# Routing on VectorE: ranks written in order, seven steps for the deviations, one summed piece of squares, and ScalarE's second exponentials behind two drains

## Chip, cores and metric

One Trainium2 chip, all eight cores, one program on each. The metric is the device time in microseconds of the slowest core. Each core handles one of the eight sequences of 1024 tokens for the dense parts, and all 8192 tokens for the routing, because one expert's rows are gathered over the whole batch.

## What is computed

Each token row of 256 numbers is normalised (LayerNorm); to the input are added a linear attention of the normalised rows and a mixture of experts of them. Cut to what the change touches:

```python
xn = _layernorm(x, axis=-1)
x = x + attn(xn, q, k, log_decay, norm_weight, o_w) + ffn(xn, w_gate, w1, w2, w3, sw1, sw2, sw3, expert_bias)
# ffn
scores = softmax(xf @ w_gate.T)                       # 8192 x 8
s = (scores + expert_bias).reshape(N, 4, 2)
group_scores = s.sum(-1); top_groups = top_k(group_scores, 2)
masked = where(group kept, s, -inf); topk_idx = top_k(masked, 2)
weights = take_along_axis(scores, topk_idx)
flat_idx = topk_idx.reshape(-1)                       # expert numbers 0..7, used as row numbers
out = shared.at[flat_idx].add(routed_out)             # so only rows 0..7 of the batch get routed work
```

The expert numbers themselves serve as row numbers, so only eight rows get the routed part, one row for each core. It needs the rank of every expert for every token, a count for each expert, and a weighted sum of a gated product over all tokens.

## The kernel before, in words

Five engines run queues written out by hand, and semaphores tie them together; the order of the work on an engine is the order of the source.

*Input.* SP loads the core's own rows (own), then the transposed tokens of all other cores in seven pieces of 1024 tokens (xt), then weights.

*Logits and squares.* For each piece j ScalarE squares the tokens into sq or sq_b (squares, L355), and TensorE multiplies the piece by the gate weights (route_x) and its squares by a column of 1/256 (route_squares, L908), both through route_products (L880): blocks of 32 weight columns, four side by side, 256 tokens each, for both halves k of the 256 input numbers. So a piece has 8 products of x and 8 of squares. They add up in one bank, which ScalarE copies out (copy_logits), and TensorE transposes it (route_transposes, L918). Pieces 0 to 3 are the first batch, 4 to 7 the second. Between these blocks TensorE does the shared expert's first products (up_part, L868), with 128 weight columns and 512 tokens each.

*Routing.* VectorE goes through both batches one after the other. route_stats (L568) takes mean and mean square, subtracts the largest logit and finds the reciprocal deviation from a first guess by three Newton steps of three instructions (L591 to L595). route_scale multiplies; ScalarE takes the exponentials (router_exp, L372); route_scores (L611 to L616), route_groups (L625 to L647) and route_ranks (L667 to L694) compare and add 2-byte ranks, own_part and route_rows (L705 to L711) and row_parts (L715, L717) make each token's place and weight for this core's expert. picked (L694) of both batches is what TensorE counts (L1049), and from counts and places VectorE makes the weight blocks ws (weights, L803 to L814) for four chunks of tokens. TensorE transposes each (weight_transposes, L1078), they are copied back (copy_weights, L819), and TensorE gathers (L1094) and reduces (L1109) with them; ScalarE's Silu (L469) lies between.

*Dense parts.* o_part and d_part (L925) are the output products of attention and of the shared expert, two token tiles a call, four calls each, one bank for each kind. So o_part(1) needs the bank that ScalarE empties in drain_o(0) (L423), and d_part(1) needs drain_d(0) (L428). VectorE adds the drained parts to own (L511, L516), and SP stores own in four parts. The core's routed row has small steps of its own: row_h on GpSimd (L319), row_ht and row_rms on ScalarE (L435, L436), row_rms and row_en on GpSimd (L326 to L330), products L1059 on TensorE; a_parts (L321 and L450) belongs to the experts' first products for that row.

*Order around the change.* ScalarE's queue (L373 on) has row_act, row_up, router_exp(1), drain_o(0), a dummy Silu that loads its table (silu_first), row_ht, row_rms, drain_d(0), drain_o(1). GpSimd's has row_h, a_parts, then row_rms and row_en. ScalarE needs another function table for exponentials than for Silu.

Of the kernel before, what the change touches and what calls it, by code (L numbers as in the profile page):

```python
# [4 lines left out]
P = 128  # L5
CORES = 8
DIM = 256
KC = DIM // P
# [9 lines left out]
E, GRP, HID = 8, 4, 128  # L18
# [15 lines left out]
PIECES = [(at, HALF) for at in range(HALF, TOKENS, HALF)]  # L34
OWN_PARTS = 4
OT = NT * TT // OWN_PARTS
ROW_BUFS = 4
RSQRT_GUESS = 1597463007.0


# [8 lines left out]
def build(nc, x_t, x_own, x_row, small, w_up, w_down, w_o, w1, w2, w3, identity, consts, out_own, out_row):  # L49
# [13 lines left out]
    with ctx:  # L63
        def sb(name, shape, dt=f32):
            return ctx.enter_context(nc.sbuf_tensor(name, shape, dt))

        def sem(name):
            return ctx.enter_context(nc.semaphore(name))
# [57 lines left out]
        power = sb("power", [P, 1])  # L126
        silu_first = sb("silu_first", [P, 1])
        rstd = sb("rstd", [P, NT * TT])
# [99 lines left out]
        o_added, y_ready = sem("o_added"), sem("y_ready")  # L228
        sq_ready = sem("sq_ready")
        x_routed, sq_routed = sem("x_routed"), sem("sq_routed")  # L230
# [53 lines left out]
        def _(pool):  # L284
# [13 lines left out]
            def token_scale(i):  # L298
# [20 lines left out]
            G.tensor_tensor(row_h[:, :], row_act[:, :], row_up[:, :], ALU.mult).then_inc(row_prod, 1)  # L319
            pool.wait_ge(a_step, 3)  # L320
            G.tensor_tensor(a_parts[:, :, 2, :], a_f[:, :].unsqueeze(1).to_broadcast([P, 4, E]),  # L321
                            a_h[:, :].bitcast(f32).unsqueeze(1).to_broadcast([P, 4, E]), ALU.subtract)\
                .then_inc(a_step, 1)

            pool.wait_ge(row_ht_ready, 2)
# [5 lines left out]
                            row_rms[:, :].unsqueeze(1).to_broadcast([P, KC, SLOT]), ALU.mult)\  # L331
                .then_inc(row_en_ready, 1)

        @block.scalar
        def _(act):
# [33 lines left out]
            def router_exp(b):  # L369
                act.wait_ge(scaled, b + 1)  # L370
                at = slice(CT * BATCHES[b][0], CT * BATCHES[b][1])
                A.activation(prob[:, at, :], prob[:, at, :], ACT.Exp).then_inc(exp_ready, 1)  # L372

# [98 lines left out]
        def _(dve):  # L472
# [95 lines left out]
            def route_stats(b):  # L568

                stat = lt[b].rearrange("p (t r) -> p t r", r=SLOT)[:, :, 0:STAT * (tiles_of(b) // CT)]  # L570
                stat = stat.rearrange("p t (a r) -> p a t r", r=STAT)
                mean, square, raw = stat[:, :, :, EO], stat[:, :, :, EO + 1], stat[:, :, :, 0:E]
                x, nx, y, t = of(b, var), of(b, half_var), of(b, tok_rstd), of(b, newton_t)
                dve.wait_ge(lt_ready, b + 1)
                mark(b, V.tensor_copy(by_chunk(b, newton_t), mean))
                after(b)
                mark(b, V.scalar_tensor_tensor(x, t, -1.0, t, ALU.mult, ALU.mult))
                after(b)
                mark(b, V.scalar_tensor_tensor(by_chunk(b, var), by_chunk(b, var), LN_EPS, square, ALU.add, ALU.add))
# [3 lines left out]
                mark(b, V.tensor_scalar(nx, x, -0.5, None, ALU.mult))  # L583
# [6 lines left out]
                for _ in range(3):  # L590
                    mark(b, V.tensor_tensor(t, y, y, ALU.mult))  # L591
                    after(b)
                    mark(b, V.tensor_tensor(t, t, nx, ALU.mult))
                    after(b)
                    mark(b, V.scalar_tensor_tensor(y, t, 1.5, y, ALU.add, ALU.mult))  # L595
                    after(b)
                if b == 0:
                    mark(b, V.memset(tok_rstd[:, 0:OWN_TILES], 1.0))
                    after(b)
# [19 lines left out]
            def route_groups(b):  # L619
# [16 lines left out]
                mark(b, V.tensor_tensor(rk[:, :, 2:4], far[:, 0], far[:, 1], ALU.add))  # L636
                mark(b, V.scalar_tensor_tensor(rk[:, :, 0:2].rearrange("p t i -> p i t"), far[:, :, :, 0], -1.0,
                                               far[:, :, :, 1], ALU.mult, ALU.subtract))
                after(b)
# [10 lines left out]
            def route_ranks(b):  # L650
# [50 lines left out]

            def route_rows(b):
# [4 lines left out]
                V.tensor_tensor(of(b, place), of(b, pos), of(b, own_rank), ALU.add).then_inc(row_ready, 1)  # L707
                chosen = of(b, prob)[:, :, E]
# [75 lines left out]
            own_part(0)  # L784
            route_rows(0)
            row_parts(0)
# [7 lines left out]
            own_part(1)  # L794
            route_rows(1)
            row_parts(1)

# [27 lines left out]
            dve.wait_ge(ends_sb, 1)  # L825
            dve.wait_ge(row_ready, 2 * NB)
            weights(0)
            weights(1)
            dve.wait_ge(res_in, 16)
# [3 lines left out]
            add_d_parts(slice(0, 4))  # L833
            copy_weights(1)
            weights(2)
            add_o_parts(slice(4, 6))
            copy_weights(2)
            weights(3)
            add_d_parts(slice(4, 6))
            copy_weights(3)  # L840
            add_o(3)
# [11 lines left out]
        def _(pe):  # L853
# [54 lines left out]
            def route_squares(j, stop=False):  # L908

                a, h = j // 2, j % 2  # L910
                pe.wait_ge(sq_ready, j)
                route_products(a, [wsq[:, :]] * KC, [sq_of[a][:, k, :] for k in range(KC)], slice(h, h + 1),
                               stop=stop).then_inc(sq_routed, 1)
# [79 lines left out]
            route_x(4, start=True)  # L993
            route_squares(4)
            pe.wait_ge(silu_ready, 1)
            up_part(1, 0, 0)
            route_x(5)
            route_squares(5)
            route_x(6)
            pe.wait_ge(h_ready, 1)  # L1000
            up_part(1, 0, 1)
            route_squares(6)
            route_x(7)
            route_squares(7, stop=True)
            pe.wait_ge(silu_ready, 2)
            up_part(1, 1, 0, [0])
            route_transposes(1)
            up_part(1, 1, 0, [1])
            up_part(1, 1, 1)
# [214 lines left out]
```

## Time and profile before

| | |
|---|---|
| median of 3 runs | 78.39 us (78.39 to 78.71) |
| the profiled execution | 78.31 us |
| its span, slowest core (core 3) | 76.5 us; the other cores 75.4 to 76.3 |
| TensorE busy | 71.2 us, 93% of the span |
| VectorE | 59.2 us, 77% |
| ScalarE | 47.6 us, 62% |
| GpSimd | 9.7 us, 13% |
| mean granted TensorE clock of that core | 1.000 |

The span runs from the first to the last instruction of a core; the time of the execution has some 1.8 us around it. Busy shares tell which engine is full, not which one sets the end: for that one follows the chain of waits, and the idle time in front of an instruction with what ended it. Times in the timelines are microseconds from the span's start.

### The profile page before, as it was taken

To read this page: it belongs to the slowest core of one execution; us is meant where nothing else is said; L and a number is where in the kernel's file an instruction comes from. 1 tells how busy PE (TensorE), PEld (TensorE's weight loads), DVE (VectorE), ACT (ScalarE), POOL (GpSimd) and SP (SyncE) were. 2 spreads that over 40 slices of the span, in tenths; PEclk is the share of its full clock that TensorE was granted. 3 is DMA by queue.
4 is the path that set the end of the run, shared out by engine and by line. 5 is a ranking of instruction groups with operands and counts; after the bars stand their busy time and mean duration, and the time that the engine had idled before them with its cause. 6 is when DMAs were issued, how large, how long until landed. Compare 5 with 4: busy or idle time off the path is not lost.

```text
span 76.5 us, 1901 instructions; the slowest of 8 cores (75.4 to 76.5 us)
## 1 busy us (share of the span) xinstructions
PE 71.2 (93%) x744; PEld 46.1 (60%) x744; DVE 59.2 (77%) x197; ACT 47.6 (62%) x69; POOL 9.7 (13%) x30
## 2 busy tenths in 40 slices
PE   3999896999999999999999999999799999999970
PEld 3999742636553453534453887358486777767750
DVE  2076767899999588699999999999989998982210
ACT  0296655399992959949493759835546644769200
POOL 6017227400000003500000200000700000000000
PEclk9999999999999999999999999999999999999999
DMA  1899999999999899830999894000000024032100
GB/s 13 248 195 276 319 305 276 306 353 351 381 304 347 308 317 349 291 116 11 302 246 296 233 385 173 17 0 0 0 9 4 0 102 172 0 137 107 39 9 1
DMA packets 4681, 13.96 MB, mean 182 GB/s; under 512 B 568, under 2 KB 832, under 8 KB 4544
## 3 DMA queue, kind: packets, MB, share of 16 engines
q1 hardware_dynamic: 4216, 13.63, 55.9%
q10 hardware_dynamic: 456, 0.21, 1.3%
q8 instruction: 6, 0.10, 0.6%
q14 instruction: 3, 0.02, 0.1%
HBM read 12.79 MB, written 1.05 MB: 181 GB/s over the span
## 4 chain that ended last, share of the span: by engine, by line
PE 75%; DMA 10%; POOL 3%; ACT 3%; DVE 2%; SPq 2%; issue 1%; POOLq 0%; DVEq 0%
PE pair L925 18%; PE pair L880 17%; PE pair L868 16%; DMA own<-x_own 10%; PE pair L1109 6%; PE pair L1094 4%; PE pair L1078 3%; PE pair L1036 2%; PE pair L1059 2%; PE pair L948 2%; ACT xn L383 1%; PE pair L859 1%; PE pair L889 1%; PE pair L918 1%; SPq L261 1%
## 5 line engine op out<-in xcount | busy, mean ns | idle before, releaser
L868 PE MATMUL pair<-xnt,wup 128*128 128x512 f32 x32 | 15.9, 611 | 0.0
L469 ACT ACTIVATE xt<-pair 128x1024 f32<-128x1024 f32 (+1 forms) x9 | 8.1, 929 | 3.9 <-PE pair L1094 3.9
L948 PE MATMUL pair<-ones 128*128 128x128 f32 x48 | 8.5, 335 | 1.3 <-DVE ones_b L722 1.3
L948 PEld LDWEIGHTS pair<-ones 128*128 128x128 f32 x48 | 7.6, 243 | 1.5 <-DVE ones_b L722 1.3
L355 ACT ACTIVATE sq_b<-xt 128x2048 f32<-128x2048 f32 x4 | 7.6, 1908 | 1.1 <-DMA xt<-x_t 1.0
L925 PE MATMUL pair<-wdn,xn 128*128 128x256 f32 x32 | 8.1, 392 | 0.0
L925 PE MATMUL pair<-wo,e_sb 128*128 128x256 f32 x32 | 8.0, 389 | 0.0
L868 PEld LDWEIGHTS pair<-xnt,wup 128*128 128x128 f32 x32 | 5.3, 190 | 4.6 <-issue 4.3
L880 PE MATMUL pair<-xt,wgx 128*32 128x256 f32 x112 | 7.4, 382 | 0.0
L925 PEld LDWEIGHTS pair<-wdn,xn 128*128 128x128 f32 x32 | 5.7, 189 | 1.7 <-issue 0.8
L925 PEld LDWEIGHTS pair<-wo,e_sb 128*128 128x128 f32 x32 | 5.7, 190 | 1.1 <-ACT xt L423 0.2
L355 ACT ACTIVATE sq<-xt 128x2048 f32<-128x2048 f32 x3 | 5.7, 1909 | 0.8 <-DMA xt<-x_t 0.8
L486 DVE BATCH_NORM_STATS2 stats<-own 128x6 f32<-128x256 f32 x8 | 3.0, 418 | 3.7 <-DMA own<-x_own 3.7
L880 PEld LDWEIGHTS pair<-xt,wgx 128*32 128x32 f32 x112 | 3.3, 109 | 3.4 <-issue 1.5
L1109 PE MATMUL pair<-xt,ws 128*32 128x128 f32 x128 | 4.9, 278 | 0.0
L383 ACT ACTIVATE xn<-own,shift,rstd 128x256 f32<-128x256 f32 x5 | 2.9, 597 | 2.9 <-POOL shift L305 2.9
L880 PE MATMUL pair<-sq_b,wsq 128*32 128x256 f32 x64 | 4.2, 380 | 0.0
L1094 PE MATMUL pair<-a_blk,ws_tr_sb 64*128 64x256 f32 x32 | 3.7, 322 | 0.0
L1109 PEld LDWEIGHTS pair<-xt,ws 128*32 128x32 f32 x128 | 3.1, 109 | 1.1 <-issue 0.3
L859 PE MATMUL pair<-ident,xn 128*128 128x128 f32 x16 | 2.5, 281 | 1.2 <-ACT xn L383 1.2
L317 POOL TENSOR_TENSOR rms<-rms,power 128x8 f32<-128x8 f32 x1 | 1.6, 1633 | 15.7 <-DVE rms L543 15.7
L428 ACT ACTIVATE xt<-pair 128x512 f32<-128x512 f32 x3 | 1.8, 598 | 2.9 <-PE pair L925 2.9
(182 smaller groups left out, 127.6 us busy)
## 6 DMA issues: line engine op xcount, KB each, us to landing
xt<-x_t SPq DMA_DIRECT2D x7, 1024.0 KB, 17.7
xt<-w SPq DMA_DIRECT2D x4, 512.0 KB, 8.2
own<-x_own SPq DMA_DIRECT2D x4, 256.0 KB, 5.8
sq<-w SPq DMA_DIRECT2D x1, 1024.0 KB, 12.7
out_own<-own SPq DMA_DIRECT2D x4, 256.0 KB
wup<-w_up SPq DMA_DIRECT2D x1, 512.0 KB, 7.6
wdn<-w_down SPq DMA_DIRECT2D x1, 256.0 KB, 21.4
wo<-w_o SPq DMA_DIRECT2D x1, 256.0 KB, 18.8
```

What stands on the lines that cost most here:

```text
L355: A.activation(sq_of[a][:, :, h * HALF:h * HALF + HALF], xt[:, :, HALF * j:HALF * j + HALF], ACT.Square).then_inc(sq_ready, 1)
L383: A.activation(xn[:, n, :], own[:, n, :], ACT.Identity, bias=shift[:, n:n + 1], scale=rstd[:, n:n + 1]).then_inc(xn_ready[i], 1)
L469: A.activation(s_rows[:, n % ROW_BUFS, part], z[n % 2][:, part], ACT.Silu).then_inc(row_act_ready, 1)
L486: V.bn_stats(stats[:, t, :], own[:, t, :]).then_inc(stat_step, 1)
L859: last = T.transpose(tp[i // 2][k][:, (at + t) * P:(at + t + 1) * P], xn[:, OT * i + t, k * P:(k + 1) * P], ident)
L868: last = T.matmul(up[i][2 * m + n], wup[:, k, cols], xnt[:, i, k, :], start=(k == 0), stop=(k == KC - 1))
L880: last = T.matmul(to[:, halves, :], w[:, SLOT * slot:SLOT * slot + SLOT], groups[:, c, halves, :], start=(start and j == 0), stop=(stop an ...
L925: last = T.matmul(bank_of[:, t * DIM:(t + 1) * DIM], rows_of(t, k), w[:, k, :], start=(k == 0), stop=(k == KC - 1))
L948: T.matmul(bank[6][:, 0:P], ones[:, :], ones[:, :], start=True, stop=True)
L1078: last = T.transpose(p_wst[:, j * P:(j + 1) * P], ws[:, t:t + 4, :].rearrange("p t r -> p (t r)"), ident)
L1094: last = T.matmul(z[n % 2][:, u * TILE + j * DIM:u * TILE + (j + 1) * DIM], ws_t[q][rows_u, at * P:(at + 1) * P], a_blk[rows_u, :, :].rear ...
L1109: last = T.matmul(p_acc[SLOT * c:SLOT * c + SLOT, :], ws[:, 8 * n + j, :], s_rows[:, n % ROW_BUFS, at * HID:(at + 1) * HID], start=(n == 0 ...
```

## The change

- route_squares(4), the first piece of the second batch: VectorE first adds the two halves of its squares (sum_squares), and TensorE multiplies once, 4 products instead of 8.
- TensorE's second batch is reordered, with the products of squares later.
- The deviation takes a fourth-order step of four instructions and one Newton step, seven in all instead of nine, in units of 3/8; the exponential takes that factor as its scale.
- In route_groups and route_ranks three instructions write their results in the order of memory and read them out of order, where they did it the other way round.
- gate_mul(0, 1) goes behind the first batch's scores.
- Of the second batch, route_places (place) stays where it was; row_w and its parts go behind the first two chunks' weights, which need only the first batch's.
- ScalarE: the second exponentials go behind drain_o(0), a dummy Exp that loads the table, row_ht, row_rms and drain_d(0). The dummy Silu follows them.
- GpSimd: a_parts goes behind row_en.
- VectorE's last additions and copies change places.

```diff
+SUMMED = (4,)
+RSQRT_UNIT = 3.0 / 8.0
 # GpSimd
             G.tensor_tensor(row_h[:, :], row_act[:, :], row_up[:, :], ALU.mult).then_inc(row_prod, 1)
-            pool.wait_ge(a_step, 3)
-            G.tensor_tensor(a_parts[:, :, 2, :], ...).then_inc(a_step, 1)
...
             G.tensor_tensor(row_en[:, :, :], ...).then_inc(row_en_ready, 1)
+            pool.wait_ge(a_step, 3)
+            G.tensor_tensor(a_parts[:, :, 2, :], ...).then_inc(a_step, 1)
 # ScalarE
             A.activation(row_up[:, :], p_s[2 * SLOT:4 * SLOT, :], ACT.Copy).then_inc(row_silu, 1)
-            router_exp(1)
...
             drain_o(0)
-            A.activation(silu_first[:, :], power[:, :], ACT.Silu)
+            A.activation(exp_first[:, :], power[:, :], ACT.Exp)
...
             drain_d(0)
+            router_exp(1)
+            A.activation(silu_first[:, :], power[:, :], ACT.Silu)
             drain_o(1)
 # VectorE
+            def sum_squares(j):
+                dve.wait_ge(sq_ready, j)
+                at = slice(HALF * (j % 2), HALF * (j % 2) + HALF)
+                s = sq_of[j // 2]
+                V.tensor_tensor(s[:, 0, at], s[:, 0, at], s[:, 1, at], ALU.add).then_inc(sq_added, 1)
...
-                mark(b, V.scalar_tensor_tensor(r[:, :, 0:4].rearrange("p t i -> p i t"), by_j[:, :, :, 0], -1.0,
-                                               by_j[:, :, :, 1], ALU.mult, ALU.subtract))
+                mark(b, V.scalar_tensor_tensor(r[:, :, 0:4], by_j[:, :, :, 0].rearrange("p i t -> p t i"), -1.0,
+                                               by_j[:, :, :, 1].rearrange("p i t -> p t i"), ALU.mult, ALU.subtract))
...
-                low = r_pairs[:, :, 0, :].rearrange("p x i -> p i x")
-                mark(b, V.tensor_tensor(low, low, pairs_j, ALU.subtract))
+                low = r_pairs[:, :, 0, :]
+                mark(b, V.tensor_tensor(low, low, pairs_j.rearrange("p i x -> p x i"), ALU.subtract))
...
             read_mean_squares()
+            sum_squares(4)
+            route_scores(0)
             gate_mul(0, 1)
-            route_scores(0)
...
             own_part(1)
-            route_rows(1)
-            row_parts(1)
+            route_places(1)
...
-            dve.wait_ge(row_ready, 2 * NB)
+            dve.wait_ge(row_ready, 3)
             weights(0)
             weights(1)
+            route_rows(1)
+            row_parts(1)
```

ScalarE's queue from the drain of attention's first part on (xt is where parts are drained to, L423 attention, L428 shared expert; prob holds the exponentials). Before, followed back to the second exponentials:

```order
L372 ACTIVATE prob<-prob 128x288
L423 ACTIVATE xt<-pair1,rms 128x256 x2
L433 ACT_TABLE_LOAD
L433 ACTIVATE silu_first<-power 128x1
L435 ACTIVATE row_ht<-pair0 128x64
L436 ACTIVATE row_rms<-pair0 128x1
L428 ACTIVATE xt<-pair1 128x512
```

and now:

```order
L423 ACTIVATE xt<-pair1,rms 128x256 x2
L433 ACT_TABLE_LOAD
L433 ACTIVATE exp_first<-power 128x1
L435 ACTIVATE row_ht<-pair0 128x64
L436 ACTIVATE row_rms<-pair0 128x1
L428 ACTIVATE xt<-pair1 128x512
L373 ACTIVATE prob<-prob 128x288
L439 ACT_TABLE_LOAD
L439 ACTIVATE silu_first<-power 128x1
L423 ACTIVATE xt<-pair1,rms 128x256 x2
```

The exponentials (L372, now L373) moved behind five instructions and a table load; there are as many table loads as before.

TensorE from the second batch's first piece to its transposes (wgx: products of x, wsq: of squares, wup: the shared expert's up_part). Before:

```order
L880 MATMUL pair3<-xt,wgx 32x256 x8
L880 MATMUL pair3<-sq,wsq 32x256 x8
L868 MATMUL pair2<-xnt,wup 128x512 x2
L880 MATMUL pair3<-xt,wgx 32x256 x8
L880 MATMUL pair3<-sq,wsq 32x256 x8
L880 MATMUL pair3<-xt,wgx 32x256 x8
L868 MATMUL pair2<-xnt,wup 128x512 x2
L880 MATMUL pair3<-sq_b,wsq 32x256 x8
L880 MATMUL pair3<-xt,wgx 32x256 x8
L880 MATMUL pair3<-sq_b,wsq 32x256 x8
L868 MATMUL pair3<-xnt,wup 128x512
L918 MATMUL pair0<-ident,l_sb 128x128 x4
```

and now (L903 was L880, L891 was L868, L946 was L918):

```order
L903 MATMUL pair3<-xt,wgx 32x256 x8
L891 MATMUL pair2<-xnt,wup 128x512 x2
L903 MATMUL pair3<-xt,wgx 32x256 x8
L891 MATMUL pair2<-xnt,wup 128x512 x2
L903 MATMUL pair3<-sq,wsq 32x256 x4
L903 MATMUL pair3<-xt,wgx 32x256 x8
L903 MATMUL pair3<-sq,wsq 32x256 x8
L903 MATMUL pair3<-xt,wgx 32x256 x8
L891 MATMUL pair3<-xnt,wup 128x512
L903 MATMUL pair3<-sq_b,wsq 32x256 x16
L891 MATMUL pair3<-xnt,wup 128x512
L946 MATMUL pair0<-ident,l_sb 128x128 x4
```

The squares' products moved back, the first lost half of its eight, and the blocks of 32 and of 128 columns change places four times instead of three.

VectorE between the copies of the weights' transposes (own: the output rows; ws_tr_sb: the copy). Before:

```order
L511 TENSOR_TENSOR own<-own,xt 128x1024
L516 TENSOR_TENSOR own<-own,xt 128x1024
L819 CAST ws_tr_sb<-pair0 128x512
L803 TENSOR_TENSOR past<-place,ends 128x16x8
L808 TENSOR_TENSOR hot<-past 128x128
L810 TENSOR_TENSOR ws<-hot,row_wh 128x32x8
L814 TENSOR_TENSOR ws<-hot,row_wl 128x16x8
L511 TENSOR_TENSOR own<-own,xt 128x512
L819 CAST ws_tr_sb<-pair0 128x512
```

and now:

```order
L513 TENSOR_TENSOR own<-own,xt 128x1024
L839 CAST ws_tr_sb<-pair0 128x512
L823 TENSOR_TENSOR past<-place,ends 128x16x8
L828 TENSOR_TENSOR hot<-past 128x128
L830 TENSOR_TENSOR ws<-hot,row_wh 128x32x8
L834 TENSOR_TENSOR ws<-hot,row_wl 128x16x8
L518 TENSOR_TENSOR own<-own,xt 128x1024
L839 CAST ws_tr_sb<-pair0 128x512
```

The second large addition moved from ahead of the first of these copies to between the two, in the place of a smaller one.

## Rows read from the trace of the kernel before

**Rows 1.** Chain that ended last, TensorE, 26 to 42 us: start, us, what.
```profile
26.58 1.86 PE pair L880 x32
28.44 1.91 PE pair L868 x4
30.36 2.73 PE pair L880 x48
...
39.22 2.58 PE pair L868 x6
```
**Rows 2.** Timeline of TensorE, 42 to 67 us: start, us, engine line operation, count, idle before.
```profile
42.30 1.99 PE L925 MATMUL pair<-wo,e_sb 128*128 128x256 f32 x8
...
44.77 1.99 PE L925 MATMUL pair<-wdn,xn 128*128 128x256 f32 x8
...
54.54 0.40 PE L1049 MATMUL pair<-picked,ones_b 128*128 128x128 bf16 x4
...
55.43 0.43 PE L1059 MATMUL pair<-wdn,row_ht 128*32 128x64 f32 x16 [0.38 <-POOL row_en L330]
...
58.00 0.66 PE L1078 MATMUL pair<-ident,ws 128*128 128x128 f32 x4
...
66.45 0.65 PE L1078 MATMUL pair<-ident,ws 128*128 128x128 f32 x4
```
**Rows 3.** Timeline of VectorE, 31 to 58 us.
```profile
31.25 0.42 DVE L611 TENSOR_REDUCE total<-prob 128x32 f32<-128x256 f32 x1 [0.79 <-ACT prob L372]
...
46.31 0.41 DVE L611 TENSOR_REDUCE total<-prob 128x32 f32<-128x256 f32 x1
...
54.06 0.43 DVE L694 TENSOR_TENSOR picked<-rank,cst 128x256 bf16<-128x256 bf16 x1
...
55.28 0.27 DVE L709 SCALAR_TENSOR_TENSOR row_w<-own_rank,cst,prob 128x32 f32<-128x32 f32 x1
...
56.14 0.28 DVE L822 TENSOR_REDUCE count<-pair 128x8 f32<-128x128 f32 x1
...
57.66 0.28 DVE L814 TENSOR_TENSOR ws<-hot,row_wl 128x128 f32<-128x128 f32 x1
```
**Rows 4.** Timeline of ScalarE, 45 to 49 us.
```profile
45.23 0.44 ACT L372 ACTIVATE prob<-prob 128x288 f32<-128x288 f32 x1 [0.93 <-DVE prob L604]
45.70 0.84 ACT L423 ACTIVATE xt<-pair,rms 128x256 f32<-128x256 f32 x2
46.56 1.28 ACT L433 ACT_TABLE_LOAD   x1
...
48.12 0.60 ACT L428 ACTIVATE xt<-pair 128x512 f32<-128x512 f32 x1
48.63 0.84 ACT L423 ACTIVATE xt<-pair,rms 128x256 f32<-128x256 f32 x2
```
**Rows 5.** VectorE's groups by shape: count, busy us, mean ns of one, idle before.
```profile
L684 DVE SCALAR_TENSOR_TENSOR rank<-xt 128x128 bf16<-128x128 bf16 x2 | 1.5, 732 | 0.0
...
L689 DVE TENSOR_TENSOR rank<-rank,xt 128x128 bf16<-128x128 bf16 x2 | 0.9, 444 | 0.0
...
L637 DVE SCALAR_TENSOR_TENSOR grank<-xt 128x64 bf16<-128x64 bf16 x2 | 0.6, 292 | 0.0
...
L680 DVE TENSOR_TENSOR xt<-xt 128x128 bf16<-128x128 bf16 x2 | 0.6, 289 | 0.0
...
L682 DVE TENSOR_TENSOR rank<-xt 128x128 bf16<-128x128 bf16 x2 | 0.5, 225 | 0.0
```
**Rows 6.** Timeline of VectorE, 60 to 67 us.
```profile
60.50 1.23 DVE L516 TENSOR_TENSOR own<-own,xt 128x1024 f32<-128x1024 f32 x1
...
63.52 0.68 DVE L511 TENSOR_TENSOR own<-own,xt 128x512 f32<-128x512 f32 x1
64.52 0.69 DVE L819 CAST ws_tr_sb<-pair 128x512 fp32r<-128x512 f32 x1 [0.32 <-PE pair L1078]
...
66.11 0.28 DVE L814 TENSOR_TENSOR ws<-hot,row_wl 128x128 f32<-128x128 f32 x1
```

More of the change, by code:

```diff
@@ L126, in build @@
         power = sb("power", [P, 1])
-        silu_first = sb("silu_first", [P, 1])
+        silu_first, exp_first = sb("silu_first", [P, 1]), sb("exp_first", [P, 1])
         rstd = sb("rstd", [P, NT * TT])
@@ L228, in build @@
         o_added, y_ready = sem("o_added"), sem("y_ready")
-        sq_ready = sem("sq_ready")
+        sq_ready, sq_added = sem("sq_ready"), sem("sq_added")
         x_routed, sq_routed = sem("x_routed"), sem("sq_routed")
@@ L319, in _ @@
             G.tensor_tensor(row_h[:, :], row_act[:, :], row_up[:, :], ALU.mult).then_inc(row_prod, 1)
-            pool.wait_ge(a_step, 3)
-            G.tensor_tensor(a_parts[:, :, 2, :], a_f[:, :].unsqueeze(1).to_broadcast([P, 4, E]),
-                            a_h[:, :].bitcast(f32).unsqueeze(1).to_broadcast([P, 4, E]), ALU.subtract)\
-                .then_inc(a_step, 1)
             pool.wait_ge(row_ht_ready, 2)
@@ L332, in _ @@
                 .then_inc(row_en_ready, 1)
+            pool.wait_ge(a_step, 3)
+            G.tensor_tensor(a_parts[:, :, 2, :], a_f[:, :].unsqueeze(1).to_broadcast([P, 4, E]),
+                            a_h[:, :].bitcast(f32).unsqueeze(1).to_broadcast([P, 4, E]), ALU.subtract)\
+                .then_inc(a_step, 1)
         @block.scalar
@@ L371, in router_exp @@
                 at = slice(CT * BATCHES[b][0], CT * BATCHES[b][1])
-                A.activation(prob[:, at, :], prob[:, at, :], ACT.Exp).then_inc(exp_ready, 1)
+                A.activation(prob[:, at, :], prob[:, at, :], ACT.Exp, scale=RSQRT_UNIT).then_inc(exp_ready, 1)
             act.wait_ge(small_in, 16)
@@ L582, in route_stats @@
                 mark(b, V.tensor_scalar(y.bitcast(i32), x.bitcast(i32), -0.5, RSQRT_GUESS, ALU.mult, ALU.add))
-                mark(b, V.tensor_scalar(nx, x, -0.5, None, ALU.mult))
+                mark(b, V.tensor_scalar(nx, x, -0.5 * RSQRT_UNIT * RSQRT_UNIT, None, ALU.mult))
                 after(b, 2)
@@ L588, in route_stats @@
                 after(b)
[L590 to L596, printed above, removed]
+                mark(b, V.tensor_tensor(t, y, y, ALU.mult))
+                after(b)
+                mark(b, V.tensor_tensor(t, t, x, ALU.mult))
+                after(b)
+                mark(b, V.scalar_tensor_tensor(t, t, -10.0 / 3.0, t, ALU.add, ALU.mult))
+                after(b)
+                mark(b, V.scalar_tensor_tensor(y, t, 5.0, y, ALU.add, ALU.mult))
+                after(b)
+                mark(b, V.tensor_tensor(t, y, y, ALU.mult))
+                after(b)
+                mark(b, V.tensor_tensor(t, t, nx, ALU.mult))
+                after(b)
+                mark(b, V.scalar_tensor_tensor(y, t, 1.5, y, ALU.add, ALU.mult))
+                after(b)
                 if b == 0:
-                    mark(b, V.memset(tok_rstd[:, 0:OWN_TILES], 1.0))
+                    mark(b, V.memset(tok_rstd[:, 0:OWN_TILES], 1.0 / RSQRT_UNIT))
                     after(b)
@@ L636, in route_groups @@
                 mark(b, V.tensor_tensor(rk[:, :, 2:4], far[:, 0], far[:, 1], ALU.add))
-                mark(b, V.scalar_tensor_tensor(rk[:, :, 0:2].rearrange("p t i -> p i t"), far[:, :, :, 0], -1.0,
-                                               far[:, :, :, 1], ALU.mult, ALU.subtract))
+                mark(b, V.scalar_tensor_tensor(rk[:, :, 0:2], far[:, :, :, 0].rearrange("p i t -> p t i"), -1.0,
+                                               far[:, :, :, 1].rearrange("p i t -> p t i"), ALU.mult, ALU.subtract))
                 after(b)
@@ L700, in own_part, with route_places @@
                                         own_one_b[:, :].unsqueeze(1).to_broadcast([P, tiles_of(b), E]), ALU.mult))
-            def route_rows(b):
+            def route_places(b):
                 after(b)
@@ L707, in route_rows @@
                 V.tensor_tensor(of(b, place), of(b, pos), of(b, own_rank), ALU.add).then_inc(row_ready, 1)
+            def route_rows(b):
                 chosen = of(b, prob)[:, :, E]
@@ L784, in _ @@
             own_part(0)
+            route_places(0)
             route_rows(0)
@@ L825, in _ @@
             dve.wait_ge(ends_sb, 1)
-            dve.wait_ge(row_ready, 2 * NB)
+            dve.wait_ge(row_ready, 3)
             weights(0)
             weights(1)
+            route_rows(1)
+            row_parts(1)
+            dve.wait_ge(row_ready, 2 * NB)
             dve.wait_ge(res_in, 16)
@@ L832, in _ @@
             add_o_parts(slice(0, 4))
-            add_d_parts(slice(0, 4))
             copy_weights(1)
             weights(2)
-            add_o_parts(slice(4, 6))
+            add_d_parts(slice(0, 4))
             copy_weights(2)
             weights(3)
+            add_o_parts(slice(4, 6))
+            copy_weights(3)
             add_d_parts(slice(4, 6))
-            copy_weights(3)
             add_o(3)
@@ L910, in route_squares @@
                 a, h = j // 2, j % 2
-                pe.wait_ge(sq_ready, j)
-                route_products(a, [wsq[:, :]] * KC, [sq_of[a][:, k, :] for k in range(KC)], slice(h, h + 1),
+                halves = range(KC)
+                if j in SUMMED:
+                    pe.wait_ge(sq_added, SUMMED.index(j) + 1)
+                    halves = range(1)
+                else:
+                    pe.wait_ge(sq_ready, j)
+                route_products(a, [wsq[:, :] for _ in halves], [sq_of[a][:, k, :] for k in halves], slice(h, h + 1),
                                stop=stop).then_inc(sq_routed, 1)
@@ L993, in _ @@
             route_x(4, start=True)
-            route_squares(4)
             pe.wait_ge(silu_ready, 1)
@@ L997, in _ @@
             route_x(5)
-            route_squares(5)
-            route_x(6)
             pe.wait_ge(h_ready, 1)
             up_part(1, 0, 1)
-            route_squares(6)
+            route_squares(4)
+            route_x(6)
+            route_squares(5)
             route_x(7)
-            route_squares(7, stop=True)
             pe.wait_ge(silu_ready, 2)
             up_part(1, 1, 0, [0])
+            route_squares(6)
+            route_squares(7, stop=True)
+            up_part(1, 1, 0, [1])
             route_transposes(1)
-            up_part(1, 1, 0, [1])
             up_part(1, 1, 1)
```

## Prediction

> **What bounds the kernel now.** I read the chain of waits first. From 26.58 us to the end it is almost nothing but TensorE [rows 1], so time is won only by work taken off TensorE or by a wait taken away from it, and lost by a wait put before it. The timeline of TensorE on the slowest core then shows where it does wait: 0.38 us idle before the small products of L1059, which ends on GpSimd's row_en; and the counts (L1049) at 54.54 start only 0.05 us after VectorE's picked of the second batch, which starts at 54.06 and takes 0.43 [rows 2, 3]. So VectorE is a second chain, as long as TensorE's, from the second batch's scores at 46.31 on. The third thing to see is why those scores start there: in the timeline of ScalarE the second exponentials (prob, L372) are done at 45.23 + 0.44 = 45.67, before VectorE is free for them [rows 3, 4]. A later exponential moves picked at once, and the counts with it.
>
> **TensorE, 26 to 42 us.** Piece 4 loses half of its products of squares. Two pieces (x32) take 1.86 us and three (x48) 2.73, so one takes 0.87 and the half 0.435 [rows 1]. But the pieces are also cut up differently. Products in blocks of 32 columns and of 128 columns do not follow each other for nothing: the 128-column products take 2.58 for six passes, 0.43 each, when nothing changes before them, and 1.91 instead of 1.72 for four after a block of the other kind, 0.19 more; x32 takes 0.12 more than two times 0.87 [rows 1]. Before there are three changes to and fro in this stretch, now four: 0.31 us more. Net gain: 0.435 - 0.31 = **0.12 us**. No new wait arises: TensorE comes to the summed squares after piece 4, two up_parts and piece 5, at 26.58 + 0.99 + 1.91 + 0.99 + 1.91 = 32.4. VectorE makes the sum, 1.23 us for 128x1024 numbers, where a gate product of 128x512 (0.68, as the addition of that size) and 0.79 of idle time stood before the first scores at 31.25 [rows 3, 6]: it is through by 31.25 - 0.79 - 0.68 + 1.23 = 31.0.
>
> **GpSimd.** row_en no longer stands behind a_parts; the 0.38 us before L1059 go [rows 2]. What it needs of ScalarE is there at 46.6 (below), 9 us before, for three short operations.
>
> **ScalarE: the exponentials move behind drain_o(0), a table load and drain_d(0).** o_part(0) ends at 42.30 + 1.99 = 44.29, now 44.17. The two drains take 46.56 - 45.70 = 0.86; the table load, a dummy and two small copies 48.12 - 46.56 = 1.56 (the load merely changes its table) [rows 2, 4]. So ScalarE is ready for drain_d(0) at 44.20 + 0.86 + 1.56 = 46.62, and its input d_part(0) ends at 44.77 + 1.99 - 0.12 = 46.64 [rows 2]. Drain from 46.67 for 48.63 - 48.12 = 0.51, exponentials 0.44 [rows 4]: done at 47.62, and VectorE starts its scores at 47.65 (I put 0.03 for each handover, as between 45.67 and 45.70). That is **1.34 us later** than 46.31. Behind them Silu's table is loaded again, which with its dummy takes under 1.56: drain_o(1) begins by 49.2 instead of 48.63, and TensorE needs it only for o_part(2), which before began near 54.54 - 1.99 = 52.5 [rows 2].
>
> **VectorE.** The two steps fewer for deviations in each batch, and what the moved gate product (at most 0.68) costs the first batch, all lie ahead of 47.65. Without any Newton gain VectorE is ready at 46.31 + 0.68 - 0.67 = 46.3, so it stands idle for over 1.3 us: I cost them at nothing. The cover is ScalarE's late exponentials; without it the two steps would be worth about as much as they take.
> In-order ranks stand behind the exponentials and count in full. L684 takes 732 ns, L689 444 and L637 292 for half the elements [rows 5]; their 2-byte results are written 16, 8 and 8 bytes apart. Rewritten they write in order and read 128 bytes apart. L680 has the same 128 elements and writes in order: 289 ns [rows 5]. By it they save 0.44 and 0.16, and the half-size one about 0.07 (an estimate: 0.22 instead of 0.29): **0.67 us**. No row reads 2-byte elements 128 bytes apart; the bounds are 0 (the reads cost what the writes did) and 0.8 (the two of 128 as short as L682, 225 ns, which fills the other half of the same tile in order). I take 0.67, since L680 is the nearest in how it reads.
> So picked ends at 54.49 + 1.34 - 0.67 = 55.16 and the counts start at 55.21, where TensorE would have been there by 54.42: a new wait of 0.8 us. L1059 could start 0.51 after L1049 (55.43 - 0.38 - 54.54): 55.72, which is **0.29 later** than 55.43 although its own wait is gone [rows 2].
> row_w and its parts, 56.14 - 55.28 = 0.86, go behind the first weights: these end at 57.66 + 0.28 + 1.34 - 0.67 - 0.86 = 57.75, so they no longer hold up the transposes (now 58.00, 0.06 behind 57.94) [rows 2, 3]. On this core that gives back up to 0.15: L1078 is **0.15 to 0.29 late**; I take 0.2.
>
> **The last stretch.** Between the second and third copy of weights stood an addition of 128x512 (63.52, 0.68) and then idle time; now the one of 128x1024, 1.23 [rows 6]. The copy at 64.52 starts 0.14 to 0.23 later than TensorE's shift alone makes it, and the weights behind it (66.11 + 0.28) were ready 0.06 before the transposes at 66.45 [rows 2, 6]. So TensorE waits another **0.15 us** or so. The stores of the outputs move back with the additions by under 3 us and the last by under 1; it was issued over 4 us before the end, so I cost it at nothing.
>
> **Sum.** 0.2 + 0.15 = 0.35 us late. The profiled execution took 78.31 us (span 76.5): 78.66. The median of the runs is 0.08 above it, so the forecast is **78.7 us**, which is 0.4% more. About 0.5% (0.39 us: 78.0 to 78.8) is what a measurement of this kernel can tell from no change.
>
> **Rivals.** First, *the reads pay*. What costs in L684 is that every access goes to another place, and the new form does that with two inputs instead of one output. For it: cost grows with the distance (444 at 8 bytes, 732 at 16 for the same count) [rows 5]. Against it: L680 reads every second element and pays nothing visible. If nothing is saved, picked is late by another 0.67: 79.4 us. It decides from a saving below about 0.6 us, where the sum passes 78.8.
> The Trainium skill, "SBUF — State Buffer", section on the DMA port swizzle, says that SBUF is served in lines of 16 bytes, and that each access which goes to a new line pays. By that rule every read of the new form pays. The trace agrees for the writes of L684; L689 has two writes to a line and pays as well, so the rule is not all of it.
> Second, *faster: VectorE does not hold the counts*. TensorE would then keep its 0.12 and the 0.38, and lose the 0.15 at the end: about 78.0. For that picked must be ready by 54.4, which asks for over 1.4 us of savings where the three operations take 1.47 together, or for exponentials 0.8 us earlier, which ScalarE's order forbids as long as d_part(0) ends at 46.6. Nothing in these rows speaks for it but that TensorE's own chain does get 0.5 shorter.
> Third, *the summed squares come late*: VectorE reads two SBUF operands there and GpSimd works at the same time. It would have to slip by 1.4 us before TensorE waits at 32.4, and by more before the scores at 47.65 do; nothing in the rows says so.
>
> **How the numbers follow.** Forecast (78.4 to 78.8) 0.45; reads pay in part or in full (78.8 to 79.4) 0.38; faster 0.10; late sum or other waits 0.07, mostly slower. So faster by over 0.5%: 0.10; within: 0.48; slower: 0.42. The range goes from 78.1 (savings of 0.8, no wait at the end, and some of the faster case) to 79.4 (no savings). The likeliest case alone would be 78.4 to 78.8.
>
> **What would show it.** Right: VectorE idle for over a us before the second scores, released by ScalarE's prob at about 47.6; a wait of TensorE for picked of 0.6 to 0.9 us, none for row_en; L684's successor near 290 ns; a second short wait at the last transposes of weights; four pairs of changes in 26 to 42 us. Wrong: scores near 46, no wait for picked, or rank operations as long as before.

## The result and the profile after

The changed kernel takes 78.9 us (median of 11 runs, 78.54 to 79.62) against 78.38 for the kernel before in the same comparison: ratio 1.0079, 95% interval 1.0054 to 1.0104. It is slower, and by more than the 0.5% that were called no change. Medians here and below count every run; the ratios leave out the few that fell into a slower state of the chip.

The profiled execution took 79.3 us; its slowest core is core 1, span 77.5 (76.3 to 77.5 on all). First its list of waits, then ScalarE's timeline (start, us, engine line operation, count, idle before):

```profile
DVE total L627 <- ACT prob L373: 2.5, 1, 2.5
...
PE pair L1077 <- DVE picked L710: 1.0, 1, 1.0
```

```profile
45.06 0.84 ACT L423 ACTIVATE xt<-pair,rms 128x256 f32<-128x256 f32 x2 [1.39 <-PE pair L953]
45.92 1.28 ACT L433 ACT_TABLE_LOAD   x1
47.21 0.20 ACT L433 ACTIVATE exp_first<-power 128x1 f32<-128x1 f32 x1
...
47.48 0.60 ACT L428 ACTIVATE xt<-pair 128x512 f32<-128x512 f32 x1
47.96 0.45 ACT L373 ACTIVATE prob<-prob 128x288 f32<-128x288 f32 x1
48.42 1.28 ACT L439 ACT_TABLE_LOAD   x1
```

Both drains and the table load run ahead of the exponentials without a pause, and the exponentials end at 48.41, where [rows 4] had 45.67. (0.67 us of this difference is only that TensorE is that much later on this core: its row products begin at 42.40, those of core 3 before at 41.73.) VectorE shows what that does:

```profile
44.66 1.28 DVE L509 TENSOR_TENSOR xn<-xn,pair 128x512 f32<-128x512 f32 x2
48.44 0.42 DVE L627 TENSOR_REDUCE total<-prob 128x32 f32<-128x256 f32 x1 [2.50 <-ACT prob L373]
...
55.57 0.42 DVE L710 TENSOR_TENSOR picked<-rank,cst 128x256 bf16<-128x256 bf16 x1
...
56.80 0.28 DVE L842 TENSOR_REDUCE count<-pair 128x8 f32<-128x128 f32 x1
```

It is through with its gate products at 45.94 and idles 2.5 us. In [rows 3] it was busy up to 46.31 and went straight on. On TensorE the wait is the gap of 0.95 us before the counts, while L1087, the old L1059 of [rows 2], waits for nothing any more. The second thing to see is the start of the last transposes of weights:

```profile
53.21 1.89 PE L953 MATMUL pair<-wo,e_sb 128*128 128x256 f32 x8
56.05 0.40 PE L1077 MATMUL pair<-picked,ones_b 128*128 128x128 bf16 x4 [0.95 <-DVE picked L710]
56.28 0.28 PE L1083 MATMUL pair<-ident,a_parts 128*128 128x128 f32 x1
56.49 0.43 PE L1087 MATMUL pair<-wdn,row_ht 128*32 128x64 f32 x16
...
66.85 0.50 PE L1122 MATMUL pair<-a_blk,ws_tr_sb 64*128 64x256 f32 x4
67.44 0.66 PE L1106 MATMUL pair<-ident,ws 128*128 128x128 f32 x4
```

Between the last two lie 0.59 us; before it was 66.45 - 65.99 = 0.46. The three rewritten operations, and the one I had taken for their measure (by shape: count, busy us, mean ns):

```profile
L700 DVE SCALAR_TENSOR_TENSOR rank<-xt 128x128 bf16<-128x128 bf16 x2 | 0.8, 403 | 0.0
...
L705 DVE TENSOR_TENSOR rank<-rank,xt 128x128 bf16<-128x128 bf16 x2 | 0.6, 286 | 0.0
...
L696 DVE TENSOR_TENSOR xt<-xt 128x128 bf16<-128x128 bf16 x2 | 0.6, 286 | 0.0
...
L653 DVE SCALAR_TENSOR_TENSOR grank<-xt 128x64 bf16<-128x64 bf16 x2 | 0.4, 219 | 0.0
```

**A table for all runs.** Cores begin a microsecond apart, so absolute times of two cores say little. Distances between starts of the same TensorE instructions are almost the same on every core, so I cut the span at these starts, in each run's profile on all eight cores, and took medians. The columns: A from the last of the first batch's transposes (L918) to the row products (L1016); B to the counts (L1049); C to L1059; D to the first transposes of weights (L1078); E to the third; F from there to the last; G to the end of the span. So B holds the wait for picked, C the one for row_en, D a wait for the first weights, E one for the first gathers, F one for the last weights. All in us, with the median time of each kernel and its ratio to the kernel before in the same comparison. The kernel before took 78.38 us there for the changed kernel, 78.35 for the first four experiments, 78.22 for the next four and 78.29 for the last two, so rows are compared by their ratios.

| kernel | A | B | C | D | E | F | G | time | ratio (95%) |
|---|---|---|---|---|---|---|---|---|---|
| before | 16.28 | 12.54 | 0.89 | 2.41 | 5.83 | 2.57 | 10.08 | 78.38 | |
| before, core 3 alone | 16.28 | 12.81 | 0.89 | 2.57 | 5.88 | 2.57 | 10.06 | | |
| changed | 16.18 | 13.64 | 0.44 | 2.41 | 5.83 | 2.70 | 10.08 | 78.90 | 1.0079 (1.0054 to 1.0104) |
| exponentials first | 16.18 | 12.54 | 0.43 | 2.41 | 5.82 | 2.70 | 10.08 | 77.71 | 0.9925 (0.9892 to 0.9957) |
| additions back | 16.18 | 13.65 | 0.44 | 2.41 | 6.51 | 2.57 | 10.07 | 79.40 | 1.0134 (1.0090 to 1.0179) |
| ranks back | 16.18 | 14.20 | 0.44 | 2.41 | 5.83 | 2.70 | 10.07 | 79.25 | 1.0125 (1.0082 to 1.0167) |
| three blocks | 15.85 | 13.64 | 0.44 | 2.41 | 5.83 | 2.70 | 10.07 | 78.66 | 1.0038 (1.0012 to 1.0065) |
| Newton back | 16.18 | 13.64 | 0.44 | 2.41 | 5.83 | 2.69 | 10.07 | 78.96 | 1.0091 (1.0058 to 1.0123) |
| no sum | 16.62 | 13.65 | 0.44 | 2.41 | 5.83 | 2.70 | 10.07 | 79.20 | 1.0108 (1.0078 to 1.0138) |
| GpSimd alone | 16.28 | 12.59 | 0.44 | 2.80 | 5.87 | 2.57 | 10.08 | 78.00 | 0.9978 (0.9945 to 1.0011) |
| best | 15.85 | 12.54 | 0.43 | 2.41 | 5.83 | 2.57 | 10.08 | 77.33 | 0.9877 (0.9847 to 0.9907) |
| exponentials first, ranks back | 16.18 | 12.54 | 0.43 | 2.41 | 5.82 | 2.70 | 10.07 | 77.90 | 0.9940 (0.9904 to 0.9976) |
| the same, Newton back too | 16.18 | 13.05 | 0.44 | 2.41 | 5.83 | 2.70 | 10.07 | 78.64 | 1.0018 (0.9984 to 1.0053) |

The change reads in two rows: A -0.10, B +1.10, C -0.45, F +0.13, in all +0.68 us, where the times differ by 0.52 in medians and 0.62 by the ratio.

### The profile page after: what moved, and what is told of

Read it like the earlier page. It is cut to its first block, busy times and chain, and to the rows that moved or that the text cites. A ratio compares the mean times of both kernels' runs of the same rounds, so it can differ in the third digit from the quotient of the medians.

```text
span 77.5 us, 1883 instructions; the slowest of 8 cores (76.3 to 77.5 us)
## 1 busy us (share of the span) xinstructions
PE 71.3 (92%) x736; PEld 46.4 (60%) x736; DVE 58.3 (75%) x194; ACT 47.4 (61%) x70; POOL 10.8 (14%) x30
## 4 chain that ended last, share of the span: by engine, by line
PE 63%; DVE 16%; DMA 8%; ACT 5%; issue 3%; POOL 1%; SPq 0%; DVEq 0%; ACTq 0%
PE pair L891 19%; PE pair L903 16%; DMA own<-x_own 8%; PE pair L953 7%; PE pair L1137 4%; PE pair L1122 3%; PE pair L976 2%; PE pair L882 2%; PE pair L1087 2%; PE pair L1106 2%; ACT L433 2%; PE pair L912 1%; DVE own L518 1%; PE pair L946 1%; ACT xt L423 1%
## 5 line engine op out<-in xcount | busy, mean ns | idle before, releaser
L891 PE MATMUL pair<-xnt,wup 128*128 128x512 f32 x32 | 16.2, 614 | 0.0
L976 PE MATMUL pair<-ones 128*128 128x128 f32 x48 | 9.0, 351 | 1.3 <-DVE ones_b L741 1.3
L976 PEld LDWEIGHTS pair<-ones 128*128 128x128 f32 x48 | 8.2, 259 | 1.5 <-DVE ones_b L741 1.3
L891 PEld LDWEIGHTS pair<-xnt,wup 128*128 128x128 f32 x32 | 5.2, 189 | 4.5 <-issue 4.2
L903 PE MATMUL pair<-xt,wgx 128*32 128x256 f32 x112 | 7.4, 382 | 0.0
L903 PEld LDWEIGHTS pair<-xt,wgx 128*32 128x32 f32 x112 | 3.3, 109 | 3.4 <-issue 1.5
L319 POOL TENSOR_TENSOR rms<-rms,power 128x8 f32<-128x8 f32 x1 | 2.5, 2544 | 15.2 <-DVE rms L545 15.2
L903 PE MATMUL pair<-sq_b,wsq 128*32 128x256 f32 x64 | 4.0, 380 | 0.0
L423 ACT ACTIVATE xt<-pair,rms 128x256 f32<-128x256 f32 x6 | 2.5, 467 | 2.2 <-PE pair L953 2.2
L304 POOL TENSOR_TENSOR rstd<-var_eps,power 128x2 f32<-128x2 f32 x4 | 2.9, 722 | 6.4 <-DVE neg_mean L494 6.4
```

Of the source, the lines that this page charges most:

```text
L304: G.tensor_tensor(rstd[:, at], var_eps[:, at], power[:, :].to_broadcast([P, OT]), ALU.pow)\
L423: A.activation(o_part_sb[:, n, :], o_bank[:, t * DIM:(t + 1) * DIM], ACT.Copy, scale=rms[:, at:at + 1])\
L891: last = T.matmul(up[i][2 * m + n], wup[:, k, cols], xnt[:, i, k, :], start=(k == 0), stop=(k == KC - 1))
L903: last = T.matmul(to[:, halves, :], w[:, SLOT * slot:SLOT * slot + SLOT], groups[:, c, halves, :], start=(start and j == 0), stop=(stop an ...
L976: T.matmul(bank[6][:, 0:P], ones[:, :], ones[:, :], start=True, stop=True)
```

## The experiments

**Exponentials first.**

```diff
             A.activation(row_up[:, :], p_s[2 * SLOT:4 * SLOT, :], ACT.Copy).then_inc(row_silu, 1)
+            router_exp(1)
...
             drain_o(0)
-            A.activation(exp_first[:, :], power[:, :], ACT.Exp)
+            A.activation(silu_first[:, :], power[:, :], ACT.Silu)
...
             drain_d(0)
-            router_exp(1)
-            A.activation(silu_first[:, :], power[:, :], ACT.Silu)
```

> The changed kernel with ScalarE's second exponentials back in front of drain_o(0), as before the change; all else as changed. Theory (the late exponentials hold picked, and picked holds the counts): VectorE goes from its gate products straight to the second scores, near 45.9 instead of 48.4 us; the 0.95 us wait of TensorE for picked is gone; TensorE loses nothing for drain_o(0), which ends at about 46.3 where o_part(1) needs it at 47.3. Time about 1.0 us below the changed kernel: 77.9 us, ratio to the kernel before 0.993. Rival (the loss is in the rank operations, whose reads pay, or in the last additions): the wait moves elsewhere and the time stays within 0.3 us of 78.9. Second rival (the drains were put first for a reason: TensorE waits for the bank of o_part(1)): a wait at o_part(1) of up to 0.5 us, time 78.4.

Measured: 77.71 us. The wait for picked is gone, and nothing came in its place. The timelines of this run's slowest core, ScalarE, TensorE and VectorE:

```profile
44.44 0.44 ACT L373 ACTIVATE prob<-prob 128x288 f32<-128x288 f32 x1
44.90 0.84 ACT L424 ACTIVATE xt<-pair,rms 128x256 f32<-128x256 f32 x2
```

```profile
46.72 1.89 PE L952 MATMUL pair<-wo,e_sb 128*128 128x256 f32 x8
...
54.39 0.39 PE L1076 MATMUL pair<-picked,ones_b 128*128 128x128 bf16 x4
```

```profile
52.42 0.42 DVE L709 TENSOR_TENSOR picked<-rank,cst 128x256 bf16<-128x256 bf16 x1
```

The first drains end at 45.74, a microsecond before o_part(1) asks for their bank, so the second rival falls. picked is ready at 52.84, 1.55 us before TensorE comes. The late exponentials cost 1.2 us of time (ratios 1.0079 and 0.9925) and 1.10 in column B, all that the change lost there. Without them the changed kernel is 0.75% below the kernel before.

**Additions back.**

```diff
             add_o_parts(slice(0, 4))
+            add_d_parts(slice(0, 4))
             copy_weights(1)
             weights(2)
-            add_d_parts(slice(0, 4))
+            add_o_parts(slice(4, 6))
             copy_weights(2)
             weights(3)
-            add_o_parts(slice(4, 6))
-            copy_weights(3)
             add_d_parts(slice(4, 6))
+            copy_weights(3)
```

> The changed kernel with VectorE's last additions and copies of weights in the order before the change. Theory: the large addition between the second and third copy makes the last transposes of weights wait 0.13 us; without it 0.13 to 0.15 less, 78.75 us, and the 0.46 us between the last gather ahead of them and the transposes are back, where the changed kernel has 0.59. Rival (what is lost there is the moved row_w and its parts): no change in that distance.

Measured: 79.40 us, slower instead of faster. The 0.13 us of column F do come back, but E grows by 0.68. VectorE and TensorE of this run:

```profile
54.60 0.42 DVE L710 TENSOR_TENSOR picked<-rank,cst 128x256 bf16<-128x256 bf16 x1
...
59.85 1.22 DVE L513 TENSOR_TENSOR own<-own,xt 128x1024 f32<-128x1024 f32 x1
61.16 1.23 DVE L518 TENSOR_TENSOR own<-own,xt 128x1024 f32<-128x1024 f32 x1
62.31 0.68 DVE L839 CAST ws_tr_sb<-pair 128x512 fp32r<-128x512 f32 x1
```

```profile
55.08 0.40 PE L1077 MATMUL pair<-picked,ones_b 128*128 128x128 bf16 x4 [0.95 <-DVE picked L710]
...
63.05 0.50 PE L1122 MATMUL pair<-a_blk,ws_tr_sb 64*128 64x256 f32 x4 [0.62 <-DVE ws_tr_sb L839]
```

The same two places in the kernel before:

```profile
61.73 0.69 DVE L819 CAST ws_tr_sb<-pair 128x512 fp32r<-128x512 f32 x1
```

```profile
62.48 0.50 PE L1094 MATMUL pair<-a_blk,ws_tr_sb 64*128 64x256 f32 x4
```

Two large additions no longer fit ahead of the first copy, and the gather waits for it. VectorE is not slower there: from the start of picked to this copy it takes 7.71 us, before 7.67 (61.73 - 54.06), as row_w and its parts stood ahead of the additions in both kernels. It is TensorE that comes sooner. Without its wait it would be at the gather 63.05 - 0.62 - 55.08 = 7.35 us after the counts; before it was there after 62.48 - 54.54 = 7.94, on a core with 0.45 of wait in C and 0.16 in D. I had looked at the stretch behind the second copy alone. So the new order of the additions is needed once those waits are gone, and costs 0.13 us where the old one would cost 0.68. No run shows what it would cost with row_w back in front of the counts and the exponentials late.

**Ranks back.** The three operations as before the change; the largest:

```diff
-                mark(b, V.scalar_tensor_tensor(r[:, :, 0:4], by_j[:, :, :, 0].rearrange("p i t -> p t i"), -1.0,
-                                               by_j[:, :, :, 1].rearrange("p i t -> p t i"), ALU.mult, ALU.subtract))
+                mark(b, V.scalar_tensor_tensor(r[:, :, 0:4].rearrange("p t i -> p i t"), by_j[:, :, :, 0], -1.0,
+                                               by_j[:, :, :, 1], ALU.mult, ALU.subtract))
```

> The changed kernel with the three rank operations writing out of order and reading in order, as before the change. Theory (the in-order writes save 0.57 to 0.63 us between the second exponentials and picked, and all of it counts, because picked holds TensorE): wait for picked 1.55 us instead of 0.95, time 0.6 us more: 79.5 us. Rival (the reads pay as much as the writes did): no difference.

Measured: 79.25 us, and 0.56 us more in column B. So writing in order does save what the durations say, 0.33 + 0.16 + 0.07, and in the changed kernel all of it counts on the way to the counts.

**Three blocks.**

```diff
             route_x(7)
-            pe.wait_ge(silu_ready, 2)
-            up_part(1, 1, 0, [0])
             route_squares(6)
             route_squares(7, stop=True)
-            up_part(1, 1, 0, [1])
+            pe.wait_ge(silu_ready, 2)
+            up_part(1, 1, 0, [0])
             route_transposes(1)
+            up_part(1, 1, 0, [1])
             up_part(1, 1, 1)
```

> The changed kernel with the squares of pieces 6 and 7 right behind piece 7, so that blocks of 32 and of 128 weight columns change places three times instead of four between piece 4 and the second batch's transposes; the same products. Theory (one change to and fro costs 0.31 us of TensorE, and d_part(0) sets when the exponentials come): 0.31 us less all the way down, 78.6 us, wait for picked as long as before. Rival (the cost of a change is hidden by some wait, or the copy of the logits comes too late for the transposes): the same time.

Measured: 78.66 us. Column A falls by 0.33 us, on all cores, with the same products; the transposes do not wait for the copied logits, as up_part covers that copy here as well. A change from 32-column to 128-column blocks and back costs TensorE a third of a microsecond, and the change of the kernel had bought one.

**Newton back.** The seven instructions as three steps of three, and RSQRT_UNIT = 1.

```diff
-                mark(b, V.scalar_tensor_tensor(t, t, -10.0 / 3.0, t, ALU.add, ALU.mult))
...
+                for _ in range(3):
+                    mark(b, V.tensor_tensor(t, y, y, ALU.mult))
+                    after(b)
+                    mark(b, V.tensor_tensor(t, t, nx, ALU.mult))
+                    after(b)
+                    mark(b, V.scalar_tensor_tensor(y, t, 1.5, y, ALU.add, ALU.mult))
+                    after(b)
```

> The changed kernel with three Newton steps of three instructions for the deviations, as before the change (nine instead of seven in each batch, 0.45 us more a batch on VectorE). Theory: all of it lies ahead of the second exponentials, for which VectorE idles 2.5 us in the changed kernel, so the 0.9 us are swallowed: same time as changed, 78.9 us, idle time before the second scores down to about 1.6 us. Rival (VectorE's time counts wherever it lies): 0.4 to 0.9 us slower.

Measured: 78.96 us, and every column as in the changed kernel. The list of waits shows where the two instructions a batch went:

```profile
DVE total L620 <- ACT prob L373: 1.6, 1, 1.6
```

2.5 us of idle time became 1.6. The shorter deviations only let VectorE wait longer.

**No sum.**

```diff
-SUMMED = (4,)
+SUMMED = ()
...
-            sum_squares(4)
```

> The changed kernel with no summed piece: TensorE multiplies both halves of piece 4's squares again, in the changed order, and VectorE makes no sum. Theory: the stretch from the first batch's transposes to the row products takes 0.43 us more on TensorE, d_part(0) and with it the exponentials and picked come later by as much: 79.35 us. Rival (VectorE's sum costs what TensorE saves): the same time.

Measured: 79.20 us; column A is longer by 0.44, what half of a piece's products take (0.87 / 2), and B is the same. The sum costs nothing on VectorE here, and saves TensorE what it leaves out.

**GpSimd alone.** On the kernel before, only a_parts moved behind row_en.

```diff
-            pool.wait_ge(a_step, 3)
-            G.tensor_tensor(a_parts[:, :, 2, :], ...).then_inc(a_step, 1)
...
                 .then_inc(row_en_ready, 1)
+            pool.wait_ge(a_step, 3)
+            G.tensor_tensor(a_parts[:, :, 2, :], ...).then_inc(a_step, 1)
```

> The kernel before with one edit alone: a_parts behind row_en on GpSimd. Theory: from the counts to L1059 TensorE takes 0.44 instead of 0.89 us, on every core; but the first transposes of weights then wait for VectorE, whose weights were ready only 0.06 to 0.35 us ahead of them, so 0 to 0.3 us are left, least on the cores that are slowest: 78.2 us. Rival (row_en bounds and nothing else does): 0.45 us less, 77.9 us.

Measured: 78.00 us, ratio 0.9978, which can't be told from no change. Column C loses its 0.45, and D gains 0.39 in the median (0 to 0.6 by core). On the slowest core the list of waits names the new one:

```profile
PE pair L1077 <- DVE ws L813: 0.4, 1, 0.4
```

VectorE's weights stood right behind the wait that was taken away. In the changed kernel it is the moved row_w that makes room there: its first weights end 2.55 us after the start of the counts (58.60 - 56.05), in this run 3.40 (58.42 - 55.02, core 5), and D stays at 2.41.

**Best.** The exponentials first and three blocks, as above, the additions back, and row_w and its parts back in front of the counts:

```diff
             route_places(1)
+            route_rows(1)
+            row_parts(1)
...
             weights(1)
-            route_rows(1)
-            row_parts(1)
```

> The changed kernel with the second exponentials in front of the drains, three blocks on TensorE, and row_w with its parts and the last additions where they were before the change. Theory: the gains add up, 1.1 us for picked, 0.33 for the one change of blocks less, 0.13 at the last transposes; the moved row_w is not needed, since VectorE idles over 1 us before the counts once the exponentials are early. Against the kernel before: 0.43 + 0.45 us on TensorE less, 77.25 us, ratio 0.986. Rival (row_w in front of the counts holds up the first weights again): a wait of up to 0.4 us at the first transposes of weights, 77.6 us.

Measured: 77.33 us, ratio 0.9877 (0.9847 to 0.9907): faster than the kernel before by 0.9 us (78.22 in this comparison), and than the changed kernel by about 1.6, by the two ratios. In the medians all stretches are at or next to their shortest values at once. The rival falls on seven of eight cores, where D is 2.41; on core 4 D is 0.07 and E 0.19 longer.

**Exponentials first, ranks back**, and **the same, Newton back too.** Both edits are those above, on the first experiment's kernel.

> The changed kernel with the second exponentials in front of the drains, and the three rank operations as before the change. Theory: with early exponentials picked is ready 1.55 us before TensorE comes to the counts, so that the 0.6 us a batch that the rank operations take longer (1.2 in all) are swallowed: 77.7 us as with the exponentials alone, no wait for picked. Rival (in-order ranks are worth 0.3 us or more whatever stands around them, as they were in the changed kernel): 78.0 us or more.

> The same with three Newton steps as well, 2.1 us more on VectorE than with the exponentials alone, against 1.55 us to spare. Theory: now the budget is overdrawn: the second scores start near 46.8, the exponentials end near 46.1 and push drain_o(0) so far back that TensorE waits some 0.3 us for the bank of o_part(1), and again some 0.3 us for picked; counts 0.6 us late, 78.3 us. Rival (VectorE's savings never matter once the exponentials are early): 77.7 us.

Measured: 77.90 and 78.64 us. By time the first can't be told from the exponentials alone (ratios 0.9940 and 0.9925, with intervals that overlap). With ranks back six of eight cores lose nothing in column B; core 5 loses 0.57 and core 6 0.31. There ScalarE waited for a piece of tokens, on core 5:

```profile
27.42 1.91 ACT L356 ACTIVATE sq<-xt 128x2048 f32<-128x2048 f32 x1 [1.14 <-DMA xt<-x_t]
```

The first exponentials stand behind these squares, and VectorE's whole chain behind them. So 1.55 us to spare is what a core has whose transfers came in time, and the theory holds only there. With Newton back too all cores lose 0.5 us in B. ScalarE and TensorE of the slowest:

```profile
46.10 0.44 ACT L373 ACTIVATE prob<-prob 128x288 f32<-128x288 f32 x1 [1.16 <-DVE prob L612]
46.56 0.84 ACT L424 ACTIVATE xt<-pair,rms 128x256 f32<-128x256 f32 x2
```

```profile
45.40 1.99 PE L945 MATMUL pair<-wdn,xn 128*128 128x256 f32 x8
47.46 1.99 PE L945 MATMUL pair<-wo,e_sb 128*128 128x256 f32 x8
...
55.40 0.40 PE L1069 MATMUL pair<-picked,ones_b 128*128 128x128 bf16 x4
```

o_part(1) starts 2.06 us after d_part(0) instead of 1.83 (46.59 - 44.76 in the best kernel), since the exponentials at 46.10 kept drain_o(0) back; the rest is the wait for picked. That is the state in which draining first might have a reason; it was not run there. The time, 78.64, is 0.3 above what I wrote; by the ratio it is 78.4.

## Why the prediction was right, and where not

The direction and the mechanism were right: 78.7 was forecast, 78.9 came, inside the range. But the sum had 0.35 us, and 0.52 (medians) to 0.62 (ratio) came; and I gave the larger chance to less than 0.5%, where the measured change is above that. That 78.9 lies well inside the range is in part luck: its upper end, 79.4, stood there for reads that save nothing, not for what failed. By its steps:

- *TensorE, 26 to 42 us*: 0.12 us were to be gained, 0.10 were; the sum saves 0.44 and the fourth change of blocks takes 0.33 back, each shown alone.
- *GpSimd*: 0.38 forecast, 0.45 measured, real only because the weights' wait behind it was moved as well.
- *Late exponentials*: forecast 1.34 us later than 46.31 with TensorE 0.12 ahead, which is 1.46 against the row products. Measured against their start: 48.44 - 42.40 = 6.04 after, 46.31 - 41.73 = 4.58 before, so 1.46. That is for core 3; on the others the scores began 3.68 to 4.37 us behind the row products, and are 1.7 to 2.4 later.
- *In-order ranks*: 0.67 taken, 0.56 measured. The term was mis-sized in one operation: L684's successor, L700, takes 403 ns, not 289, so it saves 0.33 instead of 0.44; L705 and L653 are as short as forecast. Why L700 is longer is not shown. It reads both inputs 128 bytes apart, so the rival of the paying reads may hold for it in part; but L653 reads both so as well, and L700 is a SCALAR_TENSOR_TENSOR where its measure L680 is a TENSOR_TENSOR, and no run separates these. The Trainium skill, "SBUF — State Buffer", section on the DMA port swizzle, has every access pay that goes to a new line of 16 bytes. By that rule L705, which reads one input so, would be longer than L696, which does not; both take 286 ns, so here it does not decide.
- *The wait for picked*: 0.8 forecast, 0.95 measured on the slowest core, of which the ranks' smaller saving accounts for 0.11. What failed in this step is its comparison with the kernel before. I summed on core 3, because it was the slowest, and its counts were 0.27 us late already and its first transposes 0.16 (second line of the table). Both delays are gone in the changed kernel, so against that core's row the first transposes come only 0.83 - 0.10 - 0.45 - 0.16 = 0.12 later, near the 0.15 to 0.29 of the forecast. On six of eight cores B was 12.54 and D 2.41, with no delay to win back: there picked was ready 0.3 to 0.8 us before TensorE came, and VectorE was not yet a chain as long as TensorE's. On these the loss ahead of the last stretch is 1.10 - 0.10 - 0.45 = 0.55. Core 3 was late because its piece 5 came late: ScalarE's squares in the trace of before wait 0.78 us for that transfer, and VectorE's chain hangs on them. In the changed kernel the idle time ahead of the second scores swallows such a delay: on cores 2 and 6 of its profile ScalarE waits 0.51 and 0.46 us for that piece, VectorE idles 2.04 and 2.05 instead of 2.5, and B is the same. What makes a core the slowest there is the time ahead of column A, 24.98 to 26.21 us by core.
- *Last stretch*: 0.15 forecast, 0.13 measured. That the new order of the additions was needed I did not see; putting the old one back showed it.
- *Newton steps at nothing*: shown by putting them back. *The late sum*: it ended at 31.33, TensorE came at 33.10. *Faster, because VectorE does not hold the counts*: ruled out by the 0.95 us.

What stays open is the size of a few tenths: times of whole runs differ from the table's sums by up to 0.3 us. One part of that is argued, not shown: the time ahead of column A differs from core to core (24.66 to 25.80 us before), and the delays of late pieces count in the kernel before. The move of gate_mul(0, 1) and that of row_w were not run alone.

## What to carry to other kernels

Before work is taken off an engine, look which wait stands behind it: seven steps for nine were worth nothing here, since VectorE waited 2.5 us for an operation of another engine all the same. When instructions are put in front of one that another engine waits for, add up the whole chain from there to where it joins the bounding engine, not the queue alone. And make the sum on several cores: the slowest one may be slow for a reason that the change happens to hide.

## What the runs showed of the hardware

GpSimd's power of 128x8 numbers takes 1.63 us in the kernel before and in the run without the sum, and 2.54 us in the changed kernel, each on all eight cores. In the changed kernel VectorE's sum of two SBUF operands runs at the same time; the sum itself takes 1.22, like any addition of that size. In the timeline of after:

```profile
30.27 2.54 POOL L319 TENSOR_TENSOR rms<-rms,power 128x8 f32<-128x8 f32 x1 [15.24 <-DVE rms L545]
```

Nothing waits for it before 45 us here, so it cost no time.
